# Grouped experts of a vision tower: token rows sorted by one-hot products on TensorE and gathered per block, in place of 68 scatters

## The chip, the cores and the metric

The kernel runs on one core of a Trainium2 chip. The metric is the device time of one execution in microseconds (us). Before the change it is 2419.18 us, the median of 3 runs (2417.32 to 2423.06).

Names used below: PE is TensorE, DVE VectorE, ACT ScalarE, POOL GpSimd. SP is the queue that issues the plain DMAs. POOL issues the indirect ones, each of which moves 128 rows to or from places that a list of indices gives.

## The reference

The program is a vision tower of nine stages on 16 items of 129 tokens of 192 numbers (T = 2064 tokens). The change lies in the third stage, a mixture of 16 experts. Each token picks 4 of them, and a shared expert is added:

```python
s_masked = jnp.where(gmask[:, :, None], s3, -jnp.inf).reshape(T, E)
_, idx = jax.lax.top_k(s_masked, TOPK_E)               # 4 of 16 experts
w = jnp.take_along_axis(orig_scores, idx, axis=1) * SCALE
w_full = jnp.zeros((T, E), xt.dtype).at[jnp.arange(T)[:, None], idx].add(w)
up = jax.nn.silu(jnp.einsum('td,edh->teh', xt, Wu) + bu)
gt = jnp.einsum('td,edh->teh', xt, Wg) + bg
act = up * gt * w_full[:, :, None]
y = jnp.einsum('teh,ehd->td', act, Wd) + w_full @ bd
sh = jax.nn.silu(xt @ sWu + sbu) * (xt @ sWg + sbg)    # shared expert
y = y + sh @ sWd + sbd
```

Two later stages are mixtures of experts as well (8 experts, 2 picked). They use the same helpers and keep the old way of sorting.

## The kernel before

Each stage is a series of blocks of code. In a block every engine has its own program in written order, semaphores tie them together, and the next block starts when all engines have ended this one. The grouped stage has three such blocks.

**route** (`route`) normalises the tokens, scores the experts and ranks them. Tokens lie in TC = 17 chunks: 16 of 128 tokens and a last one of 16. The normalised rows stand in `x_tok`, with four copies of each (ACT's `repeat`), since each copy carries its own number of the pick and its own weight in two further columns (ROW = 194). From the ranks DVE works out `pos`: the place of each of the 4 x 2064 picks in a list sorted by expert, in which each expert's part is padded to whole blocks of 128. There are NB = 80 blocks. `home` says which expert a block belongs to.

**dense** (`shared_mlp`) computes the shared expert on PE, ACT and DVE. Beside it POOL runs `scatter_rows`: for each chunk and each pick one indirect DMA that writes 128 rows of 776 bytes from `x_tok` to their places in `xs` in DRAM, 17 x 4 = 68 in all.

**mlp** (`expert_blocks`) takes the blocks. SP waits for all scatters and loads `rows` from `xs`, FETCH = 4 blocks to a DMA. For a block PE turns the rows (`turn_x`), multiplies by the expert's matrix (`climb`), turns the result (`turn_hid`) and multiplies by the second matrix (`descend`). DVE scales the result by the row's weight into `sent_rows`, a ring of RING = 4 tiles, and POOL writes it with one indirect DMA to the token's place in `z`, 80 in all. A tile of the ring may be written again when its DMA has landed (`sent`). At the end SP loads `z` back and the four picks of a token are added to `h`.

Since places of padding get no row, `embed_tokens` fills the three `xs` tensors with zeros and an index out of range at the start of the program.

Of the kernel before, what the change touches and what calls it, by code (L numbers as in the profile page):

```python
# [282 lines left out]
def embed_tokens(nc, dram, h, xn):  # L283
# [13 lines left out]
    with Stage(nc, "embed") as st:  # L297
# [32 lines left out]
        with st.block() as block:  # L330
            @block.sync
            def _(sp):
# [6 lines left out]
                for name, experts, k in ROUTED:  # L339
# [4 lines left out]
                sp.wait_ge(sem["emptied"], 16 * len(ROUTED))  # L344

# [438 lines left out]
def route(nc, dram, h, xn, name, E, k, extra, choose, prefetch, prefetched, x_tok, pos, pick, home, xn_used, epsilon=1e-5):  # L784
# [8 lines left out]
    with Stage(nc, name + "_route") as st:  # L793
# [65 lines left out]
        with st.block() as block:  # L859
            @block.sync  # L860
            def _(sp):
# [7 lines left out]
                for dst, src in prefetch:  # L869
                    sp.dma_start(dst, src).then_inc(prefetched, 16)  # L870

            @block.gpsimd
            def _(pool):
# [5 lines left out]
                pool.iota(x_tok[:, :, :, D:D + 1].bitcast(mybir.dt.int32), pattern=[[BLK, TC], [T, k], [0, 1]], base=0,  # L879
                          channel_multiplier=1).then_inc(consts, 1)  # L880
# [11 lines left out]
                          allow_small_or_imprecise_dtypes=True).then_inc(consts, 1)  # L892

# [49 lines left out]
            def _(act):  # L943
# [14 lines left out]
                def repeat(j):  # L958
# [3 lines left out]
                    for i in range(1, k):  # L962
# [20 lines left out]
            def _(dve):  # L983
# [95 lines left out]
                link(dve.tensor_copy(x_tok[:, :, :, D + 1].rearrange("p c j -> p j c"), pick[:, 0:k]))  # L1079
# [17 lines left out]
                link(dve.tensor_copy(pos[:], pos_f[:]))  # L1097
# [15 lines left out]

def scatter_rows(pool, name, x_tok, pos, xs, k, scattered):
# [9 lines left out]
def shared_mlp(nc, xn, name, units, bias, y, y_scale, w_full, w_down, ident, weights, scatter):  # L1124
# [4 lines left out]
    with Stage(nc, name + "_dense") as st:  # L1129
# [7 lines left out]
        y_ps = st.ps("y_ps", [BLK, 4 // per_bank, 512])  # L1137
        wt_ps = st.ps("wt_ps", [KW, 512]) if w_full is not None else None
# [17 lines left out]
        with st.block() as block:  # L1156
            @block.gpsimd
            def _(pool):
                scatter(pool)

            @block.tensor
            def _(pe):
# [27 lines left out]
                pe.wait_ge(loaded, count)  # L1190
                if w_full is not None:
# [54 lines left out]
            def _(dve):  # L1246
                dve.wait_ge(loaded, count)
# [13 lines left out]
def expert_blocks(nc, h, name, E, k, W, HID, pieces, act_fn, ones_row, up, down, weights, x_tok, home, xs, z, ident,  # L1261
                  scattered, scatter, y):
# [3 lines left out]
    NB = xs.shape[0] // BLK  # L1266
# [7 lines left out]
    with Stage(nc, name + "_mlp") as st:  # L1274
        rows = st.sb("rows", [BLK, 3, FETCH, ROW])
# [14 lines left out]
        rows_loaded = [st.sem(f"rows_loaded{i}") for i in range(3)]  # L1290
# [19 lines left out]

        with st.block() as block:
            @block.sync
            def _(sp):
                sp.wait_ge(scattered, 16 * TC * k)
                for q in range(NB // FETCH):
# [15 lines left out]
            def _(pool):  # L1331
# [5 lines left out]
                last_row = held_bound(pool, f"last_row_{name}", k * T - 1)  # L1337
                for b in range(NB):
                    q = b // FETCH
                    pool.wait_ge(rows_loaded[q % 3], 16 * (q // 3 + 1))  # L1340
# [3 lines left out]
                            ap=rows[:, q % 3, b % FETCH, D:D + 1].bitcast(mybir.dt.uint32), axis=0),  # L1344
# [12 lines left out]
            def _(pe):  # L1357
                def turn_x(b):
                    q = b // FETCH
                    pe.wait_ge(rows_loaded[q % 3], 16 * (q // 3 + 1))  # L1360
                    if b:
                        pe.wait_ge(xt_ready, b)
                    for m in range(2):
                        mm = pe.transpose(xt_ps[0:HALF, m * BLK:(m + 1) * BLK],
                                          rows[:, q % 3, b % FETCH, m * HALF:(m + 1) * HALF], ident[:])
# [82 lines left out]
            def _(dve):  # L1448
                for b in range(NB + 2):
# [12 lines left out]
                    if b >= 2:  # L1462
                        dve.wait_ge(y_done, b - 1)
                        if b - 2 >= RING:
                            dve.wait_ge(sent[(b - 2) % RING], 16 * ((b - 2) // RING))
                        q = (b - 2) // FETCH
                        dve.wait_ge(rows_loaded[q % 3], 16 * (q // 3 + 1))
                        dve.tensor_scalar(sent_rows[:, (b - 2) % RING, :], y_ps[:, 0:D],  # L1468
                                          rows[:, q % 3, (b - 2) % FETCH, D + 1:D + 2], None,
# [232 lines left out]
def grouped_experts(nc, dram, h, xn):  # L1702
# [3 lines left out]
    with Stage(nc, "grouped") as st:  # L1706
        r = routed_stage(nc, st, dram, "grouped", E, K, 0)
        up = st.sb("up", [HALF + 1, 2, E * 2 * HID])
# [2065 lines left out]
```

## Time and profile before

| | us |
|---|---|
| median of the runs | 2419.18 |
| profiled execution, its own time | 2420.87 |
| its span in the trace | 2419.1 |
| grouped stage: route | 187 to 249 |
| grouped stage: dense, with the scatters on POOL | 249 to 336.2 |
| grouped stage: mlp, the blocks | 340.6 to 490.9 |
| grouped stage: mlp, sums | 490.9 to 525.8 |

Over the whole span PE is busy for 83%, DVE 60%, POOL 49%, ACT 43%. Such a share is a mean over nine stages with different limits. For a change in one stage it says little: what matters is which engine the others wait for in that stage.

### The profile page before, as it was taken

The page shows a single profiled execution, that of the slowest core. Times are in us where ns is not written, and L with a number is a line of the kernel's source. Part 1 is how long each engine was busy: PE and PEld are TensorE (multiplying, and loading weights), DVE is VectorE, ACT ScalarE, POOL GpSimd, SP SyncE. Part 2 cuts the span into 40 slices and gives each one's busy share as a digit, 9 for nine tenths or more (in the row PEclk, how much of TensorE's full clock was granted, in tenths as well). Part 3 has the DMA queues.
Part 4 walks back from the last instruction along what each step waited for, and adds up shares of the span by engine and source line. Part 5 has one row for each costly group of instructions (what it writes and reads, how often), then busy time and mean ns, then how long its engine had stood idle before and what let it go on. Part 6 is the DMA issues. An engine that isn't in the chain of part 4 may idle for free. (4 is left out here: it accounts for less than half of the span.)

```text
span 2419.1 us, 31517 instructions
## 1 busy us (share of the span) xinstructions
PE 2001.4 (83%) x10068; PEld 1437.2 (59%) x10088; DVE 1442.8 (60%) x2432; ACT 1033.5 (43%) x2293; POOL 1181.2 (49%) x947
## 2 busy tenths in 40 slices
PE   7794639957999999999987879789996899917996
PEld 5583327735555655655643648655674677707995
DVE  6587114454999999999998565621244266541222
ACT  3213113316788888888884353311221133301220
POOL 1300655542899899899896551050143155242221
PEclk9895769968999999999999889789897999858997
DMA  7003123350111111111110000310122000151112
GB/s 292 12 1 88 66 75 109 96 153 36 36 53 47 43 53 41 49 53 36 54 54 18 28 13 1 93 53 1 52 68 83 12 1 1 30 173 49 39 38 85
DMA packets 76348, 138.34 MB, mean 57 GB/s; under 512 B 13761, under 2 KB 63136, under 8 KB 71261
## 3 DMA queue, kind: packets, MB, share of 16 engines
q1 hardware_dynamic: 62110, 110.81, 15.4%
q0 software_dynamic: 14080, 25.53, 3.1%
q8 instruction: 87, 1.43, 0.2%
q14 instruction: 71, 0.58, 0.1%
HBM read 93.04 MB, written 46.30 MB: 58 GB/s over the span
## 5 line engine op out<-in xcount | busy, mean ns | idle before, releaser
L2031 POOL TENSOR_TENSOR mamba_seen<-mamba_state,mamba_c_all 128x774 f32<-128x774 f32 x256 | 440.5, 1738 | 85.7 <-DVE mamba_state L2328 82.1
L2328 DVE TENSOR_TENSOR_SCAN mamba_state<-mamba_decay,mamba_inject_ps 128x774 f32<-128x774 f32 x256 | 450.0, 1758 | 1.9 <-ACT mamba_decay L2237 1.9
L2111 PE MATMUL mamba_y_ps<-mamba_seen,bimamba_ident 128*128 128x387 f32 x1024 | 376.3, 489 | 1.6 <-POOL mamba_seen L2031 1.5
L2237 ACT ACTIVATE mamba_decay<-mamba_dt,mamba_A 128x256 f32<-128x256 f32 x768 | 329.6, 499 | 10.6 <-DVE mamba_state L2328 9.0
L2314 DVE TENSOR_TENSOR mamba_inject_ps<-mamba_dtu,mamba_b_ps 128x774 f32<-128x774 f32 x256 | 248.0, 969 | 23.1 <-PE mamba_b_ps L2097 13.9
L2111 PEld LDWEIGHTS mamba_y_ps<-mamba_seen,bimamba_ident 128*128 128x128 f32 x1024 | 176.7, 192 | 86.6 <-POOL mamba_seen L2031 3.9
L3192 POOL TENSOR_TENSOR collab_keys<-collab_k_all,collab_mixing 108x1548 f32<-108x1548 f32 (+1 forms) x32 | 89.8, 2826 | 111.8 <-PE collab_s_ps L3479 58.5
L1571 POOL DMA_INDIRECT geluexp_z<-geluexp_mlp_sent_rows,geluexp_mlp_rows x40 | 53.0, 1325 | 151.1 <-DVE geluexp_mlp_sent_rows L1668 142.9
L2097 PE MATMUL mamba_b_ps<-mamba_parts,bimamba_sel 128*128 128x258 bf16 x256 | 71.9, 281 | 62.1 <-DVE mamba_inject_ps L2314 58.6
L1596 PE MATMUL geluexp_mlp_hid_ps<-geluexp_mlp_xt,geluexp_mlp_held 96*128 96x128 f32 x960 | 115.7, 278 | 0.0
L1342 POOL DMA_INDIRECT grouped_z<-grouped_mlp_sent_rows,grouped_mlp_rows x80 | 77.8, 972 | 77.3 <-DVE grouped_mlp_sent_rows L1468 58.4
L1596 PEld LDWEIGHTS geluexp_mlp_hid_ps<-geluexp_mlp_xt,geluexp_mlp_held 96*128 96x128 f32 x960 | 114.5, 195 | 0.0
L1342 POOL DMA_INDIRECT shared_z<-shared_mlp_sent_rows,shared_mlp_rows x40 | 38.9, 972 | 154.2 <-DVE shared_mlp_sent_rows L1468 152.1
L1454 DVE TENSOR_TENSOR grouped_mlp_hid<-grouped_mlp_hid_ps,grouped_mlp_s 128x128 f32<-128x128 f32 x80 | 23.3, 292 | 140.4 <-ACT grouped_mlp_s L1438 134.7
L1119 POOL DMA_INDIRECT grouped_xs<-grouped_x_tok,grouped_pos x68 | 65.9, 969 | 81.3 <-SPq L67 60.8
L2097 PEld LDWEIGHTS mamba_b_ps<-mamba_parts,bimamba_sel 128*128 128x128 bf16 x256 | 24.7, 97 | 128.3 <-DVE mamba_inject_ps L2314 115.5
L3479 PE MATMUL collab_s_ps<-collab_keys,collab_q_all 108*128 108x387 f32 (+1 forms) x256 | 95.9, 498 | 0.8 <-PEq L67 0.8
L1375 PE MATMUL grouped_mlp_hid_ps<-grouped_up,grouped_mlp_xt 96*128 (+1 forms) x320 | 90.2, 405 | 7.2 <-DVE grouped_mlp_hid L1454 4.4
L1644 ACT ACTIVATE geluexp_mlp_hid<-geluexp_mlp_hid_ps 128x768 f32<-128x768 f32 x40 | 32.4, 810 | 148.4 <-PE geluexp_mlp_hid_ps L1596 148.4
L1668 DVE TENSOR_SCALAR geluexp_mlp_sent_rows<-geluexp_mlp_y_ps,geluexp_mlp_rows 128x192 f32<-128x192 f32 x40 | 16.7, 418 | 125.5 <-PE geluexp_mlp_y_ps L1606 125.5
L1606 PE MATMUL geluexp_mlp_y_ps<-geluexp_down,geluexp_mlp_hid 128*128 x480 | 84.4, 326 | 0.0
L1256 DVE SCALAR_TENSOR_TENSOR shared_dense_hid<-shared_dense_gate_ps,shared_dense_s 128x512 f32<-128x512 f32 (+1 forms) x30 | 17.7, 588 | 110.6 <-PE shared_dense_gate_ps L1201 107.9
(776 smaller groups left out, 4621.5 us busy)
## 6 DMA issues: line engine op xcount, KB each, us to landing
mamba_c_all<-mamba_c SPq DMA_DIRECT2D x32, 1032.0 KB, 5.5
grouped_xs<-embed_empty SPq DMA_DIRECT2D x1, 7760.0 KB
grouped_mlp_rows<-grouped_xs SPq DMA_DIRECT2D x20, 388.0 KB
grouped_x_tok<-grouped_z SPq DMA_DIRECT2D x16, 384.0 KB, 6.4
geluexp_up<-in_geluexp_up SPq DMA_DIRECT2D x1, 4608.0 KB, 26.2
geluexp_down<-in_geluexp_down SPq DMA_DIRECT2D x1, 4608.0 KB, 36.9
shared_xs<-embed_empty SPq DMA_DIRECT2D x1, 3880.0 KB
geluexp_xs<-embed_empty SPq DMA_DIRECT2D x1, 3880.0 KB
```

Of the source, the lines that this page charges most:

```text
L1342: pool.indirect_dma_start(out=z, out_offset=bass.IndirectOffsetOnAxis(ap=rows[:, q % 3, b % FETCH, D:D + 1].bitcast(mybir.dt.uint32), axis=0),
L1375: mm = pe.matmul(hid_ps[:, b % 2, a, 0:part], xt[0:r, b % 2, j, :], up[0:r, j, ds(e * W + a * part, part)], start=(j == 0), stop=(j == 1))
L1596: mm = pe.matmul(hid_ps[:, b % 2, u // PER, (u % PER) * BLK:(u % PER + 1) * BLK], held[:, b % 2, j, u * 128:(u + 1) * 128], xt[:, b % 2, j ...
L1606: mm = pe.matmul(y_ps[:, b % 2, 0:D], hid[:, b % HIDS, u, :], down[:, ds(e * (U * D) + u * D, D)], start=(u == 0), stop=(u == U - 1))
L2031: pool.tensor_tensor(seen[:, s % SEEN_BUFS].rearrange("p (c n) -> p c n", c=IC), state[:, s % STATE_BUFS].rearrange("p (c n) -> p c n", c=IC),
L2097: pe.matmul(b_ps[:, 0:MT], sel[:, n, :], parts[:, t % PARTS_BUFS, :], start=True, stop=True).then_inc(sem["b_done"], 1)
L2111: mm = pe.matmul(y_ps[:, i, 0:PART], ident[:], seen[:, s % SEEN_BUFS, i * PART:(i + 1) * PART], start=False, stop=(n == STATES - 1))
L2237: ins = act.activation(decay[:, buf, c, :, a:b], by_item(dt[:, t % 2])[:, c, :, a:b], ACT.Exp, scale=A[:, back(t), c, n:n + 1])
L2314: dve.tensor_tensor(by_item(inject_ps[:, s % 2, 0:FLAT]), by_item(dtu[:, t % 2]), b_ps[:, 0:MT].rearrange("p (b n) -> p b n", b=MG).unsque ...
L2328: dve.tensor_tensor_scan(flat[0], flat[1], flat[2], 0.0, ALU.mult, ALU.add).then_inc(sem["scanned"], 1)
L3192: pool.tensor_tensor(keys[0:R[j], b % 2, j], k_all[0:R[j], j, item(b)].unsqueeze(1).broadcast_to([R[j], H, N]), mixing[0:R[j], j, :].unsqu ...
L3479: mm = pe.matmul(s_ps[:, i, 0:PER * N], q_all[0:R[j], j, patches(b)], keys[0:R[j], b % 2, j, i * PER:(i + 1) * PER, :].rearrange("p h n -> ...
```

## The change

In the grouped stage alone the rows are no longer scattered to `xs`. The tokens' rows are stored once, in order, to `stored` in DRAM, by 9 plain DMAs in route. What is sorted is only the index: for a chunk, `values` holds for each pick a row of 80 columns that is zero but at the pick's block, where it has the pick's number (and a second such row with its weight), and `hot` a row of 128 columns that is one at the pick's spot in the block. The product of the two, summed over all 17 chunks and 4 picks in one bank of PSUM (`found_ps`, 128 x 160), gives for each spot of each block which token comes there and with what weight. This happens at the head of the dense block: 8 operations of DVE for `values` and 1 for `hot` per chunk, 3 of POOL for `hot`, 4 products of PE. `read_index` then works out `source` (which token) and `target` (where the result goes). POOL gathers the rows of a block with one indirect DMA from `stored` by `source`, into the places of `x_tok` that the copies had: 40 blocks right behind the products, and each further block b + 40 in the mlp block, ahead of the scatter of block b. The filling of `xs` for this stage is dropped, and so are the copies in route.

```diff
+def spots_on_dve(dve, v, c, pick):
+    ...
+    for j in range(k):
+        block = v["block"][0:n, j, c:c + 1]
+        for i, value in enumerate((v["ids"][0:n, j, c:c + 1], pick[0:n, j, c:c + 1])):
+            dve.tensor_scalar(v["values"][0:n, c % HOT, j, i, :], v["blocks"][0:n], block, value, ALU.is_equal, ALU.mult)
+    for j in range(ON_POOL[k], k):
+        ins = dve.tensor_scalar(v["hot"][0:n, c % HOT, j, :], v["spots"][0:n], v["spot"][0:n, j, c:c + 1], None,
+                                ALU.is_equal)
+    ins.then_inc(v["spots_dve"], 1)
...
+def sum_spots(pe, v, c, found_ps):
+    ...
+    for j in range(k):
+        mm = pe.matmul(found_ps, v["hot"][0:n, c % HOT, j, :],
+                       v["values"][0:n, c % HOT, j].rearrange("p i b -> p (i b)"),
+                       start=(c == 0 and j == 0), stop=(c == TC - 1 and j == k - 1))
+    mm.then_inc(v["summed"], 1)
...
+def fetch_rows(pool, v, b, last_token):
+    i = (b // 2) % (v["G"] // 2)
+    pool.indirect_dma_start(out=v["rows"][b % v["G"]], out_offset=None, in_=v["stored"],
+                            in_offset=bass.IndirectOffsetOnAxis(ap=v["source"][:, b:b + 1], axis=0),
+                            bounds_check=last_token, oob_is_err=False).then_inc(v["rows_loaded"][i], 16)
...
             def _(pool):
-                scatter(pool)
+                if v:
+                    for c in range(TC):
+                        spots_on_pool(pool, v, c)
+                    fetch_first(pool, name, v)
+                else:
+                    scatter(pool)
...
                 pe.wait_ge(loaded, count)
+                if v:
+                    for c in range(TC):
+                        sum_spots(pe, v, c, found_ps)
...
             def _(dve):
+                if v:
+                    for c in range(TC):
+                        spots_on_dve(dve, v, c, pick)
+                    read_index(dve, v, found_ps)
                 dve.wait_ge(loaded, count)
...
                 for b in range(NB):
-                    q = b // FETCH
-                    pool.wait_ge(rows_loaded[q % 3], 16 * (q // 3 + 1))
+                    if v:
+                        if b + v["G"] < NB:
+                            pool.wait_ge(xt_done, b + 1)
+                            fetch_rows(pool, v, b + v["G"], last_token)
+                    else:
+                        rows_here(pool, b)
                     pool.wait_ge(y_ready, b + 1)
```

`v["G"]` is 40. `ON_POOL[4]` is 3 and `HOT`, the ring of the one-hot tiles, is 3.

On POOL, in the dense block, the 68 scatters to `grouped_xs` stood alone; a row of the listing is a line, an operation, what it writes and reads, and how often it comes in a row.

```order
-L1157 UNCONDITIONAL_BRANCH
-L1119 DMA grouped_xs<-grouped_x_tok,grouped_pos 10240x194 x68
+L1281 UNCONDITIONAL_BRANCH
+L1163 TENSOR_SCALAR grouped_hot<-grouped_spots,grouped_spot 128x128 x48
+L1163 TENSOR_SCALAR grouped_hot<-grouped_spots,grouped_spot 16x128 x3
+L1218 DMA grouped_x_tok<-grouped_stored,grouped_source 128x192 x40
```

In their place stand 51 small operations that must be done before the index is known, and 40 gathers behind them.

On POOL, in the mlp block, the 80 scatters to `grouped_z` followed one another; here are the first rows of the block.

```order
-L1330 UNCONDITIONAL_BRANCH
-L1333 MEMSET grouped_mlp_xt 1x512
-L1342 DMA grouped_z<-grouped_mlp_sent_rows,grouped_mlp_rows 8256x192 x80
-L1353 TENSOR_TENSOR grouped_mlp_half_sum<-grouped_x_tok 128x768 x4
-L1353 TENSOR_TENSOR grouped_mlp_half_sum<-grouped_x_tok 16x192
+L1483 UNCONDITIONAL_BRANCH
+L1486 MEMSET grouped_mlp_xt 1x512
+L1218 DMA grouped_x_tok<-grouped_stored,grouped_source 128x192
+L1500 DMA grouped_z<-grouped_mlp_sent_rows,grouped_target 8256x192
+L1218 DMA grouped_x_tok<-grouped_stored,grouped_source 128x192
+L1500 DMA grouped_z<-grouped_mlp_sent_rows,grouped_target 8256x192
```

Now a gather stands ahead of each of the first 40 scatters; the last 40 scatters follow one another as before.

On DVE, ahead of the dense block's own work, the changed kernel has for each chunk nine operations, and behind the last chunk the reading of the index, of which these are the rows.

```order
L1180 TENSOR_SCALAR grouped_hot<-grouped_spots,grouped_spot 16x128
L1201 COPY grouped_weight<-grouped_dense_found_ps 128x80
L1202 TENSOR_SCALAR grouped_gone<-grouped_dense_found_ps 128x80
L1203 TENSOR_SCALAR grouped_row<-grouped_dense_found_ps 128x80
L1205 TENSOR_SCALAR grouped_over<-grouped_dense_found_ps 128x80 x3
L1207 TENSOR_TENSOR grouped_gone<-grouped_row,grouped_gone 128x80
L1210 TENSOR_TENSOR grouped_row<-grouped_row,grouped_over 128x80 x3
L1212 CAST grouped_source<-grouped_row 128x80
L1213 CAST grouped_target<-grouped_gone 128x80
L1392 SCALAR_TENSOR_TENSOR grouped_dense_hid<-grouped_dense_gate_ps,grouped_s_bias,grouped_dense_s 128x512 x4
```

Before, the last of these rows (then line 1256) was DVE's first work in the block.

## Rows read from the trace of the kernel before

**Rows 1.** Page, costliest groups: line, engine, operation, count | busy us, mean ns | idle before.
```profile
L1342 POOL DMA_INDIRECT grouped_z<-grouped_mlp_sent_rows,grouped_mlp_rows x80 | 77.8, 972 | 77.3 <-DVE grouped_mlp_sent_rows L1468 58.4
L1119 POOL DMA_INDIRECT grouped_xs<-grouped_x_tok,grouped_pos x68 | 65.9, 969 | 81.3 <-SPq L67 60.8
```

**Rows 2.** Busy time by stretch: dense, its tail, the gap, the blocks.
```profile
core 0: us, PE busy (x) PEld busy (x) DVE busy (x) ACT busy (x) POOL busy (x), PEclk, DMA share, GB/s
249.00:291.30 42.30, 39.87 (x125) 20.48 (x125) 3.24 (x5) 10.43 (x28) 31.70 (x33) 0.82 0.22 74
291.30:336.20 44.90, 0.00 (x0) 0.00 (x0) 0.00 (x0) 0.00 (x0) 34.20 (x37) 0.50 0.21 73
336.20:340.60 4.40, 0.01 (x1) 0.04 (x1) 0.00 (x0) 0.00 (x0) 0.51 (x1) 0.50 0.53 157
340.60:490.90 150.30, 139.72 (x720) 108.64 (x720) 66.23 (x240) 48.42 (x160) 76.93 (x80) 0.97 0.31 92
```

**Rows 3.** Timeline at the head of dense: start us, length us, instruction.
```profile
249.00 1.01 PE L1169 MATMUL grouped_dense_wt_ps<-grouped_ident,grouped_w_full 128*17 128x128 f32 x4 [9.65 <-PEq L67]
249.85 1.18 POOL L1119 DMA_INDIRECT grouped_xs<-grouped_x_tok,grouped_pos  x1 [60.83 <-SPq L67]
```

**Rows 4.** Timeline from the last scatter to the first turned block.
```profile
335.31 0.84 POOL L1119 DMA_INDIRECT grouped_xs<-grouped_x_tok,grouped_pos  x1 [0.30 <-issue]
336.19 0.52 POOL L1333 MEMSET grouped_mlp_xt<- 1x512 f32 x1
337.30 1.50 SPq L1319 DMA_DIRECT2D grouped_mlp_rows<-grouped_xs  x3
340.59 0.63 PE L1364 MATMUL grouped_mlp_xt_ps<-grouped_ident,grouped_mlp_rows 128*96 128x128 f32 x2 [49.66 <-DMA grouped_mlp_rows<-grouped_xs]
```

**Rows 5.** Waits of the grouped stage: waiter <- awaited: us, times, longest.
```profile
POOL grouped_z L1342 <- DVE grouped_mlp_sent_rows L1468: 58.4, 45, 14.7
PE grouped_mlp_xt_ps L1364 <- DMA grouped_mlp_rows<-grouped_xs: 49.7, 1, 49.7
```

**Rows 6.** Instructions on the ring: ns min/median/max, first and last start us.
```profile
L1468 DVE TENSOR_SCALAR grouped_mlp_sent_rows<-grouped_mlp_y_ps,grouped_mlp_rows x80: 407/408/418, 350.2 to 489.6; 128x192 f32<-128x192 f32 x80
L1342 POOL DMA_INDIRECT grouped_z<-grouped_mlp_sent_rows,grouped_mlp_rows x80: 971/972/989, 351.4 to 490.8; - x80
```

**Rows 7.** Timeline: the last two scatters of results.
```profile
489.49 0.97 POOL L1342 DMA_INDIRECT grouped_z<-grouped_mlp_sent_rows,grouped_mlp_rows  x1 [0.32 <-issue]
490.78 0.97 POOL L1342 DMA_INDIRECT grouped_z<-grouped_mlp_sent_rows,grouped_mlp_rows  x1 [0.32 <-issue]
```

**Rows 8.** The 68 scatters of rows; then the landing of the result scatters.
```profile
L1119 POOL DMA_INDIRECT grouped_xs<-grouped_x_tok,grouped_pos x68: 842/973/1178, 249.8 to 335.3; - x68
...
DMA to landing us min/median/max: 2.1/2.3/4.1
```

**Rows 9.** Timeline in a later stage: a scatter beside a copy on DVE.
```profile
2202.64 0.96 DVE L1655 COPY geluexp_mlp_held<-geluexp_up 96x1536 f32 x1 [0.34 <-issue]
2203.09 1.37 POOL L1571 DMA_INDIRECT geluexp_z<-geluexp_mlp_sent_rows,geluexp_mlp_rows  x1 [17.22 <-DVE geluexp_mlp_sent_rows L1668]
```

**Rows 10.** Groups by shape, nearest to the one-hot operations.
```profile
L475 DVE TENSOR_SCALAR embed_diag<-embed_ones,embed_taps 96x96 f32<-96x96 f32 x7 | 1.3, 260 | 4.3 <-DMA embed_point_w<-in_embed_point_w 4.3
...
L2003 POOL TENSOR_SCALAR mamba_high<-mamba_high,mamba_consts 128x774 f32<-128x774 f32 x15 | 33.4, 2229 | 0.0
...
L2492 POOL TENSOR_SCALAR quant_xs<-quant_xs 96x688 f32<-96x688 f32 x6 | 6.7, 1109 | 0.5
```

**Rows 11.** Chain that ended last, in a later stage at full clock.
```profile
2204.75 1.95 PE geluexp_mlp_y_ps L1606 x12
2206.70 2.68 PE geluexp_mlp_hid_ps L1596 x24
```

**Rows 12.** Busy time in two later stretches, for the granted clock (PEclk).
```profile
1250.00:1300.00 50.00, 35.76 (x128) 18.67 (x129) 49.34 (x40) 36.40 (x73) 42.61 (x25) 1.00 0.14 43
1400.00:1450.00 50.00, 35.92 (x190) 21.63 (x191) 35.09 (x34) 25.98 (x47) 21.47 (x19) 0.82 0.06 15
```

**Rows 13.** Busy time in the second half of embedding.
```profile
50.00:76.80 26.80, 16.13 (x63) 10.56 (x61) 19.05 (x25) 13.18 (x28) 6.32 (x6) 0.87 0.00 1
```

More of the change, by code:

```diff
@@ L961, in repeat @@
                     act.wait_ge(normed, j + 1)
-                    for i in range(1, k):
+                    for i in range(1, 1 if inverse else k):
                         act.activation(x_tok[0:n, c0:c0 + cn, i, 0:D], x_tok[0:n, c0:c0 + cn, 0, 0:D], ACT.Copy)
@@ L1111, in held_bound, with inverse_tiles @@
     return pool.snap(register, min_val=0, max_val=bound)
+HOT = 3
+ON_POOL = {2: 1, 4: 3}
+def inverse_tiles(nc, st, dram, name, E, k, ring, x_tok):
+    NB = slots_of(E, k)
+    return dict(k=k, NB=NB, G=ring, stored=dram[name + "_stored"],
+                ids=st.sb("ids", [BLK, k, TC]), block=st.sb("block", [BLK, k, TC]), spot=st.sb("spot", [BLK, k, TC]),
+                spots=st.sb("spots", [BLK, BLK]), blocks=st.sb("block_row", [BLK, NB]),
+                hot=st.sb("hot", [BLK, HOT, k, BLK]), values=st.sb("values", [BLK, HOT, k, 2, NB]),
+                gone=st.sb("gone", [BLK, NB]), row=st.sb("row", [BLK, NB]), over=st.sb("over", [BLK, k - 1, NB]),
+                source=st.sb("source", [BLK, NB], mybir.dt.uint32), target=st.sb("target", [BLK, NB], mybir.dt.uint32),
+                weight=st.sb("weight", [BLK, NB]), rows=[x_tok[:, i % 16, 1 + i // 16, 0:D] for i in range(ring)],
+                x_stored=st.sem("x_stored"), counted=st.sem("counted"), spots_pool=st.sem("spots_pool"), spots_dve=st.sem("spots_dve"),
+                summed=st.sem("summed"), index_step=st.sem("index_step"), index_ready=st.sem("index_ready"),
+                rows_loaded=[st.dma_sem(f"rows_loaded{i}") for i in range(ring // 2)])
@@ new lines, in spots_on_pool @@
+def spots_on_pool(pool, v, c):
+    n = chunk_rows(c)
+    if c == 0:
+        pool.wait_ge(v["counted"], 2)
+    if c >= HOT:
+        pool.wait_ge(v["summed"], c - HOT + 1)
+    for j in range(ON_POOL[v["k"]]):
+        ins = pool.tensor_scalar(v["hot"][0:n, c % HOT, j, :], v["spots"][0:n], v["spot"][0:n, j, c:c + 1], None,
+                                 ALU.is_equal)
+    ins.then_inc(v["spots_pool"], 1)
+def spots_on_dve(dve, v, c, pick):
+    n = chunk_rows(c)
+    k = v["k"]
+    if c == 0:
+        dve.wait_ge(v["counted"], 2)
+    if c >= HOT:
+        dve.wait_ge(v["summed"], c - HOT + 1)
+    for j in range(k):
[4 more added lines that the diff above has]
+        ins = dve.tensor_scalar(v["hot"][0:n, c % HOT, j, :], v["spots"][0:n], v["spot"][0:n, j, c:c + 1], None,
+                                ALU.is_equal)
+    ins.then_inc(v["spots_dve"], 1)
@@ L1114, in scatter_rows, with fetch_first @@
+def fetch_first(pool, name, v):
+    last_token = held_bound(pool, f"last_token_{name}", T - 1)
+    pool.wait_ge(v["x_stored"], 16 * len(TPAIRS))
+    pool.wait_ge(v["index_ready"], 1)
+    for b in range(v["G"]):
+        fetch_rows(pool, v, b, last_token)
+    return last_token
 def scatter_rows(pool, name, x_tok, pos, xs, k, scattered):
@@ L1289, in expert_blocks @@
         one_ready = st.sem("one_ready")
-        rows_loaded = [st.sem(f"rows_loaded{i}") for i in range(3)]
+        rows_loaded = [] if v else [st.sem(f"rows_loaded{i}") for i in range(3)]
         xt_done = st.sem("xt_done")
@@ L1313, in _ @@
             def _(sp):
-                sp.wait_ge(scattered, 16 * TC * k)
-                for q in range(NB // FETCH):
+                if not v:
+                    sp.wait_ge(scattered, 16 * TC * k)
+                for q in range(0 if v else NB // FETCH):
                     if q >= 3:
@@ L1809 @@
 ROUTED = (("grouped", 16, 4), ("shared", 8, 2), ("geluexp", 8, 2))
+SCATTERED = tuple(r for r in ROUTED if r[0] not in ("grouped",))
 INNER = 2 * D
```

107 lines of the change are left out of this document (84 added, 23 removed).

## The prediction

> **What bounds the kernel now.** The page names POOL's two groups of indirect DMAs in this stage: 68 of rows and 80 of results, each 0.97 us on POOL [rows 1]. To see which of them anyone waits for, I cut the stage into stretches [rows 2]. In the first, 249 to 291.3, PE computes the shared expert (39.9 of 42.3 us busy). In the next, 291.3 to 336.2, PE, DVE and ACT do nothing at all and only POOL works: it is still scattering. So up to 336 the stage is bound by POOL, and the dense part is hidden beside it. The waits say the same: PE's longest in the stage, 49.7 us, is for the first rows [rows 5]. From 340.6 to 490.9 PE is busy for 139.7 of 150.3 us and POOL for 76.9, and POOL waits 58.4 us for DVE's `sent_rows` [rows 2, 5]: the blocks are bound by the chain through PE, and POOL has room.
>
> Three numbers carry the sum. A scatter of rows costs (335.3 - 249.8) / 67 = 1.276 us from start to start, 0.97 busy and 0.30 idle with nothing to wait for [rows 4, 8]. Two result scatters back to back stand 1.29 us apart [rows 7]. A block takes (489.6 - 350.2) / 79 = 1.765 us [rows 6].
>
> **What a gather costs.** The trace has no gather. From both sides: the shortest scatters, of the last chunk's 16 rows, take 0.84 us + 0.30 = 1.14 [rows 4, 8]; eight times the rows add only 0.13, so almost all of it is fixed cost of an issue on POOL. One beside a copy of DVE takes 1.37 + 0.30 = 1.67 [rows 9]. A gather hands POOL the same 128 indices and rows of 768 bytes against 776, so I take the ordinary scatter, 1.276, and call it c. No row excludes a cheaper one, since the direction differs; that is a rival.
>
> **The front: route and dense.** Route loses the copies on ACT and two small operations of DVE and gains three; DVE's chain sets its end, and I cost it at 0 (a small operation is some 0.2 to 0.3 us, so within 0.5 either way). The 9 stores land while DVE still ranks. The dense block starts at 249.0 [rows 3], as before.
>
> Then the products, S. PE has 17 x 4 products of 160 columns. In full precision a product is two instructions: 12 of 192 columns take 1.95 us at full clock, 0.163 each [rows 11], so 0.136 for 160 columns, 8 x 0.136 = 1.09 us a chunk, and twice that, 2.2, at the lower clock of 1.2 GHz. DVE has 9 operations a chunk. Seven of 96 columns take 1.3 us together, (1.3 - 0.26) / 6 = 0.17 to 0.18 from start to start and 0.26 each if nothing overlaps [rows 10]. POOL has three of 128 columns; its nearest rows give 1.6 ns and 2.9 ns a column [rows 10], so some 0.3 us each, 0.9 a chunk. If DVE and POOL never get in each other's way, a chunk costs DVE's 9 x 0.18 = 1.6 us, and S = 28 us. If their operations exclude one another, and DVE's lose their overlap, it costs 9 x 0.26 + 0.9 = 3.3, and S = 56. The trace has a case of getting in the way: a scatter that starts inside a copy of DVE takes 1.37 us instead of 0.97 [rows 9]. I take 2.6 us a chunk, S = 44.
>
> The Trainium skill (SBUF — State Buffer, Who interferes with whom) says that a `tensor_scalar` of DVE in a 2-port mode and a GpSimd operation hold a shared port for the whole instruction, and the second blocks. By that rule S lies at the upper end, 56, and my sum would be 12 us longer; the longer scatter agrees with it, and no row shows a stream of small operations.
>
> Reading the index: 12 dependent operations of DVE at 0.26, 3 us. Then 40 gathers, 40 x 1.276 = 51.0 us. PE's dense part (41 us) runs beside them and ends sooner, so it is hidden; if gathers were under 1 us each, it would be the dense part that ends the block. The next block needs the 0.5 us memset and some 0.3 of handover, but no load of `xs`, which cost 4.4 us [rows 2, 4]. First turned block: 249.0 + 44 + 3 + 51.0 + 0.8 = 347.8, against 340.6: **+7.2 us**. The scatters that are gone (68 x 1.276 = 86.8) have been traded for 44 + 3 + 51.
>
> **The blocks.** POOL's queue is in order. For each of the first 40 blocks it now issues a gather and a scatter, 1.276 + 1.29 = 2.57 us, against the 1.765 us that PE needs. What is queued behind the gather is the scatter; for it waits DVE, whose ring of four is full until `sent` has counted, and behind DVE PE. So these blocks run at POOL's pace. The first gather lies in the 10 us in which the first result is not ready. From the scatter of block 0 to that of block 39: 39 x 2.57 = 100.1 us. It lands 1.0 + 2.3 us later [rows 7, 8], which frees the tile of block 43, and the 36 blocks behind it need 36 x 1.765 = 63.5. Together 166.9 us, against 139.4 before (489.6 - 350.2, [rows 6]): **+27.5 us**. The gathers are not late themselves: 40 blocks of lead are 100 us.
>
> The filling dropped from embedding is hidden: after 50 us no DMA moves and the stage goes on to 76.8 [rows 13]. 0. The sums at the end stay as they are. 0.
>
> **Sum.** 2420.9 (the profiled execution, 1.7 us above the median of the runs) + 7.2 + 27.5 = 2455.6; as a median 2453.9, so **2454 us**, 1.4% slower. In terms of c and S the change is worth 79 c + S - 110.
>
> **The rivals.**
> - *The gather is cheap on POOL, and the kernel is faster.* The place is POOL's issue slot. With S = 44 the sum is zero at c = 0.84 us. At c = 0.6 it is -18.6 us, 2400 us. For it: the trace has no gather, and the 0.97 us are of scatters alone. Against it: scatters of three sizes all lie between 1.14 and 1.28.
> - *The products stage is blocked at each step*, S = 56: 2466 us. For it rows 9 and the skill's rule; against it, DVE could run ahead by the ring of three.
> - *They don't disturb each other*, S = 28: 2438 us. This and my forecast are one mechanism.
> - *PE's clock falls in the first 40 blocks.* Its share there is 1.765 / 2.57 of what it was, 0.93 x 0.69 = 64%. A stretch at 72% busy had the full clock (1.00), another at 72% had 0.82 [rows 12]. A block's own PE work is about 4 x 0.22 + 2 x 0.163 + 3 x 0.11 = 1.5 us by [rows 11], 3.0 at 1.2 GHz, 0.45 over POOL's pace: at most 40 x 0.45 = 18 us more, 2472 us.
> - *No difference*: c near 0.84, or S short and c near 1.0, where what is lost in the blocks is won back in front.
>
> **How the numbers follow.** The forecast with S from 28 to 56 holds 0.70, the blocked extreme beyond it 0.06, the falling clock 0.08, the cheap gather 0.13, no difference 0.03. Differences of 0.2%, 5 us, are about what the runs can tell. The range leaves out the cheap gather and no difference, and reaches from 2430 (S = 28 and c at 1.17, near the shortest scatters) to 2473 (the clock). Slower 0.84, within 0.2% 0.03, faster 0.13.
>
> **What would show it.** In the profile after: 40 gathers some 1.28 us apart behind the products, with PE idle for some 10 us before the first turned block near 348; in the first 40 blocks POOL with a busy share near 0.76 and hardly a wait, PE waiting for DVE or DVE for the scatter's DMA; `sent_rows` 2.57 us apart, then 1.77. The time of the products is seen from the first one-hot to the copy out of `found_ps`: 44 us, 28 to 56. What would make the prediction wrong: gathers under 0.9 us, or a PE that goes on at 1.77 us a block beside them.

## The result and the profile after

The changed kernel takes 2456.6 us, the median of 4 runs (2454.9 to 2458.4), against 2419.5 (2417.3 to 2423.1): ratio 1.0150, 95% interval 1.0134 to 1.0166. It is slower by 1.5%. Two of the twelve executions of e11 below, at 2816.9 and 11189.2 us, are left out of its ratio. In the profiled executions the span is 2452.9 us against 2419.1, +33.8.

The page's groups show on POOL 80 gathers where there were 68 scatters, each a little longer (1.01 us against 0.97), and result scatters that wait 31.9 us for DVE in place of 58.4 [rows 1].

```profile
L1500 POOL DMA_INDIRECT grouped_z<-grouped_mlp_sent_rows,grouped_target x80 | 80.1, 1001 | 45.3 <-DVE grouped_mlp_sent_rows L1625 31.9
L1218 POOL DMA_INDIRECT grouped_x_tok<-grouped_stored,grouped_source x80 | 81.1, 1014 | 32.5 <-issue 22.9
```

Busy time by stretch, with columns as in [rows 2]: products and index; the 40 gathers; the blocks with gathers between; the other blocks.

```profile
250.80:294.70 43.90, 30.79 (x147) 25.90 (x148) 41.46 (x165) 2.56 (x3) 31.39 (x51) 0.83 0.00 1
294.70:345.80 51.10, 37.59 (x115) 19.80 (x113) 3.24 (x5) 7.87 (x25) 39.18 (x40) 0.71 0.27 74
345.80:457.00 111.20, 87.81 (x396) 62.06 (x397) 36.41 (x128) 27.37 (x90) 79.91 (x79) 0.95 0.26 69
457.00:526.50 69.50, 63.32 (x325) 47.92 (x324) 31.25 (x112) 20.94 (x70) 42.48 (x44) 0.99 0.14 44
```

In the first, DVE works all the time (41.5 of 43.9 us): the products go at its pace. In the third PE, which was the bound of the blocks with 93% busy, is down to 79%. In the last it is at 91% again. The places where the stages meet, in order of time: the index's first copy, the first and the last gather ahead of the blocks, the first turned block.

```profile
291.50 0.24 DVE L1201 COPY grouped_weight<-grouped_dense_found_ps 128x80 f32<-128x80 f32 x1 [1.50 <-PE grouped_dense_found_ps L1191]
...
294.73 1.26 POOL L1218 DMA_INDIRECT grouped_x_tok<-grouped_stored,grouped_source  x1 [7.70 <-DVE grouped_target L1213]
...
345.79 1.00 POOL L1218 DMA_INDIRECT grouped_x_tok<-grouped_stored,grouped_source  x1 [0.30 <-issue]
346.83 0.52 POOL L1486 MEMSET grouped_mlp_xt<- 1x512 f32 x1
...
347.45 0.64 PE L1521 MATMUL grouped_mlp_xt_ps<-grouped_ident,grouped_x_tok 128*96 128x128 f32 x2 [13.82 <-POOL grouped_mlp_xt L1486]
```

The first turned block comes at 347.45 against 340.59 [rows 4], and PE stood idle for 13.8 us ahead of it, until POOL had issued its 40 gathers. The instructions on the ring, to be read beside [rows 6], with what DVE waits for:

```profile
L1625 DVE TENSOR_SCALAR grouped_mlp_sent_rows<-grouped_mlp_y_ps,grouped_weight x80: 407/417/420, 356.0 to 524.9; 128x192 f32<-128x192 f32 x80
L1500 POOL DMA_INDIRECT grouped_z<-grouped_mlp_sent_rows,grouped_target x80: 982/1006/1028, 356.7 to 525.6; - x80
its engine sat idle before it (us, times) until:
  DMA grouped_z<-grouped_mlp_sent_rows,grouped_target: 55.4, 33
```

From the first to the last `sent_rows` it takes 168.9 us against 139.4. DVE waits 55.4 us in 33 pieces for a tile of the ring, that is for a result scatter to land. POOL in the middle of these blocks has no such wait; each instruction begins 0.30 us behind the end of the last, and from the first result scatter (356.68) to the 40th (460.17) they stand 103.5 / 39 = 2.65 us apart, never further than 2.66:

```profile
399.13 1.02 POOL L1500 DMA_INDIRECT grouped_z<-grouped_mlp_sent_rows,grouped_target  x1 [0.31 <-issue]
400.46 1.02 POOL L1218 DMA_INDIRECT grouped_x_tok<-grouped_stored,grouped_source  x1 [0.31 <-PE grouped_mlp_xt_ps L1521]
401.79 1.02 POOL L1500 DMA_INDIRECT grouped_z<-grouped_mlp_sent_rows,grouped_target  x1 [0.30 <-issue]
403.12 1.02 POOL L1218 DMA_INDIRECT grouped_x_tok<-grouped_stored,grouped_source  x1 [0.31 <-issue]
```

So the time went to two places: +6.9 us up to the first turned block, of which some 1 us is a later start of the dense block (POOL's first instruction in it stands at 250.80, against 249.85 in [rows 3]), and +29.5 in the blocks. The whole stage starts 1.6 us later in this execution; counted from there the way to the first turned block is 5.3 us longer. The way from the first turned block to the first `sent_rows` is 1.0 us shorter than before and the last scatter follows its rows 0.5 us sooner; that gives +34.8 at the last scatter (525.6 against 490.8 in [rows 7]). The rest of the program is 1.0 us shorter in this execution, which makes +33.8.

### The profile page after: what moved, and what is told of

Read it like the earlier page. It is cut to its first block and busy times, and to the rows that moved or that the text cites. A ratio compares the mean times of both kernels' runs of the same rounds, so it can differ in the third digit from the quotient of the medians.

```text
span 2452.9 us, 31895 instructions
## 1 busy us (share of the span) xinstructions
PE 2041.6 (83%) x10204; PEld 1462.1 (60%) x10224; DVE 1486.0 (61%) x2598; ACT 1022.5 (42%) x2266; POOL 1230.5 (50%) x1012
## 5 line engine op out<-in xcount | busy, mean ns | idle before, releaser
L2472 DVE TENSOR_TENSOR mamba_inject_ps<-mamba_dtu,mamba_b_ps 128x774 f32<-128x774 f32 x256 | 248.1, 969 | 23.2 <-PE mamba_b_ps L2255 14.0
L2255 PE MATMUL mamba_b_ps<-mamba_parts,bimamba_sel 128*128 128x258 bf16 x256 | 71.9, 281 | 61.9 <-DVE mamba_inject_ps L2472 58.4
L1500 POOL DMA_INDIRECT grouped_z<-grouped_mlp_sent_rows,grouped_target x80 | 80.1, 1001 | 45.3 <-DVE grouped_mlp_sent_rows L1625 31.9
L1218 POOL DMA_INDIRECT grouped_x_tok<-grouped_stored,grouped_source x80 | 81.1, 1014 | 32.5 <-issue 22.9
L2228 PE MATMUL mamba_work_ps<-mamba_upad,mamba_diag 128*128 128x258 f32 x336 | 80.0, 380 | 0.0
```

Of the source, the lines that this page charges most:

```text
L1500: pool.indirect_dma_start(out=z, out_offset=bass.IndirectOffsetOnAxis(ap=target_row(b), axis=0), in_=sent_rows[:, b % RING, :], in_offset= ...
L2255: pe.matmul(b_ps[:, 0:MT], sel[:, n, :], parts[:, t % PARTS_BUFS, :], start=True, stop=True).then_inc(sem["b_done"], 1)
L2472: dve.tensor_tensor(by_item(inject_ps[:, s % 2, 0:FLAT]), by_item(dtu[:, t % 2]), b_ps[:, 0:MT].rearrange("p (b n) -> p b n", b=MG).unsque ...
```

## The experiments

Ratios are to the kernel before, run beside each on the same chip; its medians lay between 2419.5 and 2422.0 us, so differences of 2 us between times in microseconds say nothing. The changed kernel's ratio is 1.0150. Since the start of the stage differs by up to 4 us from one execution to the next, the profiles are compared by three lengths within the stage: S from DVE's first operation of the products to the copy out of `found_ps`; the front, from there to the first turned block; the loop, from the first `sent_rows` to the last. All are of one profiled execution each. In e3 and e4 blocks 40 to 79 multiply rows that are not theirs, so their output is not the reference's.

| | lead | S | front | loop | ratio (95% interval) |
|---|---|---|---|---|---|
| changed kernel | 40 | 40.7 | 56.0 | 168.9 | 1.0150 (1.0134 to 1.0166) |
| e1, lead 32 | 32 | 40.6 | 45.5 | 175.8 | 1.0121 (1.0104 to 1.0138) |
| e2, lead 20 | 20 | 40.7 | 44.4 | 187.0 | 1.0171 (1.0154 to 1.0188) |
| e3, no gathers in the loop | 40 | 40.6 | 55.9 | 136.9 | 1.0009 (1.0000 to 1.0019) |
| e4, 16 rows each in the loop | 40 | 40.9 | 56.0 | 164.1 | 1.0119 (1.0102 to 1.0136) |
| e5, no bound on gathers | 40 | 40.6 | 53.9 | 166.6 | 1.0130 (1.0113 to 1.0147) |
| e6, all one-hots on DVE | 40 | 47.4 | 56.2 | 168.7 | 1.0189 (1.0172 to 1.0206) |
| e7, wide operations | 40 | 40.2 | 55.9 | 168.8 | 1.0154 (1.0137 to 1.0171) |
| e8, the same as e7, lead 30 | 30 | 41.0 | 44.4 | 177.6 | 1.0124 (1.0104 to 1.0144) |
| e9, the same as e7, one one-hot on POOL | 40 | 33.2 | 55.9 | 168.9 | 1.0129 (1.0111 to 1.0148) |
| e10, wide, one one-hot on POOL, no bound, lead 30 | 30 | 33.2 | 44.4 | 174.8 | 1.0076 (1.0061 to 1.0092) |

**What sets the pace of the blocks.** First the lead:

```diff
-        v = inverse_tiles(nc, st, dram, "grouped", E, K, 40, r["x_tok"])
+        v = inverse_tiles(nc, st, dram, "grouped", E, K, 32, r["x_tok"])
```

> The changed kernel with a lead of 32 blocks in place of 40. Theory (POOL's issuing sets the pace): 8 gathers fewer ahead of the first turned block, 8 x 1.309 = 10.5 us earlier there (near 337.0); 8 blocks more at the pace of a gather and a scatter, 2.64 against 1.765, 7.0 us longer in the loop. Net -3.5 us, about 2453. Rival (the blocks are slow for another reason than the gathers between them, such as the traffic or TensorE's clock): the front is won and the loop stays at 169 us, -10.5 us, 2446.

Measured: 2452.6 us. The front is 10.5 us shorter and the loop 6.9 us longer, both as POOL's pace gives them. The rival, a loop that stays at 169, is out.

The same line with 20:

> A lead of 20 blocks. Theory: the gathers end near 320.6 and are no longer last; TensorE's dense part, which ended at 333.6, is. First turned block near 335, 12.5 us earlier; 20 blocks more at 2.64 in place of 1.765, +17.5. Net +5, about 2461.5. Rival (the pace of the blocks does not hang on the gathers): -12.5 us, 2444. A third outcome, rows that are late with so short a lead, would show as a wait of TensorE for the gathered rows and give more than 2465.

Measured: 2463.6 us, 2 more than expected. The loop is 18.1 us longer (17.5 expected). The front no longer shrinks with the gathers: 44.4 us from the copy to the first turned block, with 12 gathers fewer than in e1 only 1.1 less. Here TensorE's dense part ends last. A lead near 31 is where the two meet, and the choice of 40 cost some 4 us. PE's wait for late rows did not show up.

Then the gathers in the loop left out:

```diff
                         if b + v["G"] < NB:
                             pool.wait_ge(xt_done, b + 1)
-                            fetch_rows(pool, v, b + v["G"], last_token)
...
-    engine.wait_ge(v["rows_loaded"][(b // 2) % pairs], 32 * (b // 2 // pairs + 1))
+    engine.wait_ge(v["rows_loaded"][(b // 2) % pairs], 32)
```

> The 40 gathers within the blocks are left out; blocks 40 to 79 multiply the rows of blocks 0 to 39 again, so the output of these is not the reference's. All else stays, the wait of POOL for the turned block too. Theory: the 80 blocks run at TensorE's pace again, 1.765 each, 139 to 141 us from the first to the last scaled rows against 168.9, so 28 to 30 us less in all, about 2428. Rival (ring, landing or clock hold the blocks): less than 10 us back, 2447 or more.

Measured: 2423.9 us, 33 us less than the changed kernel, and within 0.2% of the kernel before. The ring's instruction, and what its engine waits for (line numbers are one lower here):

```profile
L1624 DVE TENSOR_SCALAR grouped_mlp_sent_rows<-grouped_mlp_y_ps,grouped_weight x80: 408/408/419, 356.7 to 493.6; 128x192 f32<-128x192 f32 x80
L1499 POOL DMA_INDIRECT grouped_z<-grouped_mlp_sent_rows,grouped_target x80: 982/982/1027, 357.9 to 494.6; - x80
its engine sat idle before it (us, times) until:
  PE grouped_mlp_xt_ps L1520: 28.8, 20
  DVE grouped_mlp_sent_rows L1624: 28.5, 38
  issue: 12.1, 22
  PE grouped_mlp_y_ps L1549: 1.3, 2
```

The wait for the landing scatter, 55.4 us in the changed kernel, has left the list. From the first `sent_rows` to the last it takes 136.9 us, 1.733 a block: 2.5 us less than before, where the loads of `xs` ran beside them (whether these are the reason was not tried). This run shows the cause directly: 40 gathers between the scatters cost 32 us.

Is it the issue or the rows that costs?

```diff
-    pool.indirect_dma_start(out=v["rows"][b % v["G"]], out_offset=None, in_=v["stored"],
-                            in_offset=bass.IndirectOffsetOnAxis(ap=v["source"][:, b:b + 1], axis=0),
+    pool.indirect_dma_start(out=v["rows"][b % v["G"]][0:n], out_offset=None, in_=v["stored"],
+                            in_offset=bass.IndirectOffsetOnAxis(ap=v["source"][0:n, b:b + 1], axis=0),
...
-                            fetch_rows(pool, v, b + v["G"], last_token)
+                            fetch_rows(pool, v, b + v["G"], last_token, 16)
```

> The 40 gathers within the blocks move 16 rows each in place of 128; of blocks 40 to 79 the other 112 rows are those of an earlier block, so the output differs there. Theory (the cost is that of an issue on POOL, not of the rows): by the scatters of 16 rows, 0.13 to 0.17 us less each, 5 to 7 us in all, about 2450.5. Rival (what costs is moving rows, or DMA engines shared with the result scatters): most of the 29.5 us comes back, about 2430.

Measured: 2449.6 us, the loop 4.8 us shorter. POOL in the same stretch:

```profile
398.41 1.02 POOL L1500 DMA_INDIRECT grouped_z<-grouped_mlp_sent_rows,grouped_target  x1 [0.30 <-issue]
399.73 0.91 POOL L1218 DMA_INDIRECT grouped_x_tok<-grouped_stored,grouped_source  x1 [0.30 <-issue]
400.95 1.02 POOL L1500 DMA_INDIRECT grouped_z<-grouped_mlp_sent_rows,grouped_target  x1 [0.31 <-issue]
```

Sixteen rows take 0.91 us of POOL, 128 take 1.02. With an eighth of the rows the loop gets back 4.8 of the 32 us: most of the cost is there with 16 rows as with 128, so it is that of issuing an indirect DMA at all. The rival (the moving of rows) would have given back most of the 32.

Does POOL pay for the bound on the index?

```diff
-                            bounds_check=last_token, oob_is_err=False).then_inc(v["rows_loaded"][i], 16)
+                            ).then_inc(v["rows_loaded"][i], 16)
```

> The gathers without the bound on their index (the index is between 0 and 2063 anyway); the result scatters keep theirs. Theory (the cost is a fixed part of each issue): gathers 1.31 us apart as before, no change, 2456. Rival (POOL pays for comparing 128 indices): each gather shorter by 0.1 to 0.3 us, 8 to 24 us in all over 80 gathers, 2432 to 2448.

Measured: 2453.0 us. The gathers ahead of the blocks take 0.95 us in place of 1.00, so the truth lies between the theory (nothing) and the rival (0.1 us or more): 0.05 us each, 4.4 us over front and loop together (2.1 and 2.3).

**What sets S.** The timeline of the changed kernel, within a chunk, first DVE's instructions (start us, length us):

```profile
262.69 0.28 DVE L1180 TENSOR_SCALAR grouped_hot<-grouped_spots,grouped_spot 128x128 f32<-128x128 f32 x1
262.88 0.31 DVE L1178 TENSOR_SCALAR grouped_values<-grouped_block_row,grouped_block,grouped_ids 128x80 f32<-128x80 f32 x1
263.12 0.31 DVE L1178 TENSOR_SCALAR grouped_values<-grouped_block_row,grouped_block,grouped_pick 128x80 f32<-128x80 f32 x1
263.35 0.44 DVE L1178 TENSOR_SCALAR grouped_values<-grouped_block_row,grouped_block,grouped_ids 128x80 f32<-128x80 f32 x1
263.71 0.32 DVE L1178 TENSOR_SCALAR grouped_values<-grouped_block_row,grouped_block,grouped_pick 128x80 f32<-128x80 f32 x1
```

And POOL's, three one-hots of a chunk in a row each:

```profile
262.12 1.86 POOL L1163 TENSOR_SCALAR grouped_hot<-grouped_spots,grouped_spot 128x128 f32<-128x128 f32 x3
264.53 1.94 POOL L1163 TENSOR_SCALAR grouped_hot<-grouped_spots,grouped_spot 128x128 f32<-128x128 f32 x3 [0.56 <-PE grouped_dense_found_ps L1191]
```

The step of a `values` is 0.23 us (263.12 to 263.35), and now and then 0.36 (263.35 to 263.71). POOL's three one-hots take 1.9 us. All four on DVE:

```diff
-ON_POOL = {2: 1, 4: 3}
+ON_POOL = {2: 1, 4: 0}
```

The rest of the edit drops POOL's count of its one-hots and TensorE's wait for it.

> All four one-hot operations of a chunk on DVE, none on POOL. Read from the profile after: the operations of `values` stand 0.232 us apart and the one of `hot` takes 0.19, in the last chunk too, where POOL is idle; in the other chunks three of nine have 0.125 more. Theory (DVE's own pace bounds the products, each POOL operation adds 0.13 to it): 8 x 0.232 + 4 x 0.19 = 2.62 us a chunk in place of 2.43, steps of 0.36 gone, S = 44 in place of 40.7, +3 us, 2459.5. Rival (the shared access is what costs): DVE's steps fall to 0.18, 2.2 us a chunk, S = 37, -4 us, 2452.5.

Measured: 2466.0 us, more than either. The steps of 0.36 are gone and the small ones stay at 0.23; from the first one-hot (254.8) to the last (297.5) it is 16 chunks of 2.63 and three steps, which is the 2.62 a chunk that was expected. But S is 47.4. Two things were left out: behind the last chunk comes what the changed kernel has too, 1.5 us until TensorE is through, and here this is 2.6 us, as TensorE's last products ran slow:

```profile
292.61 1.35 PE L1195 MATMUL grouped_dense_found_ps<-grouped_values,grouped_hot 128*128 128x160 f32 x8 [1.28 <-DVE grouped_hot L1183]
295.24 2.34 PE L1195 MATMUL grouped_dense_found_ps<-grouped_values,grouped_hot 128*128 128x160 f32 x8 [1.28 <-DVE grouped_hot L1183]
297.84 2.50 PE L1195 MATMUL grouped_dense_found_ps<-grouped_values,grouped_hot 16*128 16x160 f32 x8 [0.26 <-DVE grouped_hot L1183]
```

The same eight instructions take 1.35 us and then 2.34 and 2.50. The granted clock is 1.00 over the first of these lines (292.61 to 293.96), 0.54 over the second and 0.50 over the third: TensorE had fallen to its lower clock of 1.2 GHz. S is 6.7 us longer than in the changed kernel, the median 9.4; the rest lies outside the lengths compared here: in this execution the stage starts 2.2 us later. Steps of 0.23 us with POOL silent are what DVE needs for such an operation; POOL's one-hots, though they stretch some of its steps, are worth having.

Fewer, wider operations:

```diff
+    dve.tensor_tensor(v["same"][0:n, c % 2], v["blocks"][0:n].unsqueeze(1).broadcast_to([n, k, NB]),
+                      v["block"][0:n, :, c:c + 1].broadcast_to([n, k, NB]), ALU.is_equal).then_inc(v["same_done"], 1)
...
+    for i, value in enumerate((v["ids"], pick)):
+        ins = dve.tensor_tensor(v["values"][0:n, c % HOT, :, i, :], v["same"][0:n, c % 2],
+                                value[0:n, 0:k, c:c + 1].broadcast_to([n, k, v["NB"]]), ALU.mult)
```

> `values` of a chunk made by three operations of 320 columns (one comparison for all four picks, one product with the numbers, one with the weights) in place of eight of 80; one-hots and all else as in the changed kernel, lead 40. Theory (DVE's count of small operations sets S): some 0.4 us each, 3 x 0.4 + 0.19 + 0.4 = 1.8 us a chunk in place of 2.43, S = 30 to 31, so 10 us less, 2446.5. POOL's three one-hots, 1.9 us a chunk, then become the bound of a chunk, S = 33, if they keep 0.63 us: 2449. Rival (TensorE bounds S: its products of a chunk take up to 2.4 us at the low clock): no change, 2456.

Measured: 2457.8 us, no gain. The theory (2446.5, or 2449 with POOL as the bound) missed by 9 us or more. DVE's operations are about as short as expected (0.40 to 0.5 from start to start), but the bound moved to POOL, and POOL got slower. By shape, products only:

```profile
L1165 POOL TENSOR_SCALAR grouped_hot<-grouped_spots,grouped_spot 128x128 f32<-128x128 f32 x48 | 37.0, 790 | 60.0 <-SPq L67 60.0
L1207 PE MATMUL grouped_dense_found_ps<-grouped_values,grouped_hot 128*128 128x160 f32 x128 | 25.1, 351 | 23.2 <-POOL grouped_hot L1165 23.2
```

POOL's mean one-hot is 0.79 us against 0.63 in the changed kernel, and PE's 23.2 us of waiting are all for POOL. The rival (TensorE sets S) gives the same time, and is ruled out by this wait and by the next run. POOL's one-hots fall into two sorts: 33 of the 51 take 0.59 to 0.60 us, the other 18 take 0.9 to 1.6. With one of the four on POOL and the rest on DVE (`ON_POOL[4]` = 1, on top of the wide operations):

> The wide operations of the last experiment with only one one-hot of a chunk on POOL and three on DVE, lead 40. There POOL's three one-hots stood 0.73 us apart, slower than beside the small operations (0.61), and set S = 40.2. Theory (whichever of DVE and POOL needs longer for a chunk sets S): DVE 0.41 + 0.40 + 0.40 + 3 x 0.19 + 0.13 = 1.9 us, POOL 0.75 us, S = 34 to 35, 6 us less than the changed kernel, about 2450.5. Rival (TensorE, whose products stood at the low clock, sets it): S stays near 40, 2456.

Measured: 2452.2 us; S falls to 33.2, somewhat under what was expected, and front and loop stay. Of these 7.5 us the profiled execution is shorter by 4.0 only; behind the last result scatter, where the kernel is the same, it is 3.3 us longer. TensorE is not the bound of S. POOL and DVE beside each other in this kernel:

```profile
261.99 0.66 POOL L1165 TENSOR_SCALAR grouped_hot<-grouped_spots,grouped_spot 128x128 f32<-128x128 f32 x1 [0.42 <-PE grouped_dense_found_ps L1207]
...
267.55 1.91 POOL L1165 TENSOR_SCALAR grouped_hot<-grouped_spots,grouped_spot 128x128 f32<-128x128 f32 x1 [1.19 <-PE grouped_dense_found_ps L1207]
```

**Together.** The wide operations with all three one-hots left on POOL and a lead of 30:

> The same with a lead of 30 blocks. Theory: gathers ahead of the first turned block 13.1 us shorter, as long as TensorE's dense part ends before them (it moves forward with S too); loop 10 x 0.875 = 8.8 us longer; 4 us less than with a lead of 40, about 2443. It stays slower than the kernel before, as POOL's chain is still 30 + 3 + 160 x 1.31 = 243 us against 151 us of TensorE's blocks.

Measured: 2452.9 us, 4.9 less than with 40, and 10 more than expected, since the wide operations had not brought their gain. The loop is 8.8 us longer, as expected, and the front 11.5 us shorter, not 13.1: with 44.4 us it is TensorE's again. With S 0.8 longer that makes 1.9 us less within the stage; the rest of the 4.9 is not in it. Then wide operations, one one-hot on POOL, no bound on the gathers, a lead of 30:

> Everything that shortened something, together: wide operations, one one-hot on POOL, no bound on the gathers, a lead of 30. From the changed kernel's 2456.5: S -6, bound 80 x 0.05 = -4, lead -4: about 2442.5. Still slower than the kernel before, by 22 us, since 160 indirect DMAs at 1.28 stand where 148 stood and S comes on top; the rival would be that the parts hide one another (TensorE's dense part ends last ahead of the blocks), and the sum is near 2447.

Measured: 2440.5 us, 16 us less than the changed kernel, and still slower than the kernel before by 0.61 to 0.92%. In the profile the parts give 7.5 (S) + 11.6 (front) - 5.9 (loop) = 13.2 us, and the profiled execution was the longest of the six (2435.3 to 2445.2). The rival's mechanism came true, though not its 2447: POOL waits for the end of the dense block here, and from the copy on the front is 44.4 us once more:

```profile
325.32 0.95 POOL L1234 DMA_INDIRECT grouped_x_tok<-grouped_stored,grouped_source  x1 [0.30 <-issue]
329.33 0.52 POOL L1502 MEMSET grouped_mlp_xt<- 1x512 f32 x1 [3.07 <-POOLq L67]
```

**The kernel before, by the same saving.** Its 68 scatters have a bound that is never needed either:

```diff
-                                    in_=x_tok[0:n, c, j, :], in_offset=None, bounds_check=last_place,
-                                    oob_is_err=False).then_inc(scattered, 16)
+                                    in_=x_tok[0:n, c, j, :], in_offset=None).then_inc(scattered, 16)
```

> The kernel before, whose scatters of rows (not those of results) drop the bound on an index that is always in range, in all three stages of experts. Theory (the bound costs 0.05 us of POOL per DMA, as with the gathers): 68 scatters of the grouped stage stand 1.23 apart in place of 1.276, the first turned block comes 3.4 us earlier, 2417 or up to 3 us less where the two later stages wait for theirs too: ratio 0.9985 to 0.9975. Rival (only a gather pays for the bound): no change.

Measured: ratio 0.9998 (0.9986 to 1.0009), no change. The scatters are shorter by 0.013 us (compare [rows 8]), not by 0.05; over 68 of them that is 1 us, less than these runs can tell:

```profile
L1118 POOL DMA_INDIRECT grouped_xs<-grouped_x_tok,grouped_pos x68: 835/960/1178, 252.9 to 337.4; - x68
```

No version here beats the kernel before.

## Why the prediction held, and which of its terms were off

The sign and the mechanism held: the index and 40 gathers ahead of the blocks, then 40 blocks at POOL's pace of a gather and a scatter. That the sum came within 3 us, 2454 forecast and 2456.6 measured, is in part luck, since errors in its terms cancel. Against the profile, term by term:

- **A gather**, 1.276 us forecast. Measured 1.309 ahead of the blocks ((345.79 - 294.73) / 39; the first step is 1.56, the others 1.30). The rival of a cheap gather, c under 0.84, is out: even 16 rows take 0.91 busy and 0.30 idle in the loop. (The prediction says that the scatters of the kernel before all lie between 1.14 and 1.28 us; its own result scatters stand 1.29 apart.)
- **The products**, S = 44 forecast, 40.7 measured, but by errors that cancel. An operation of `values` steps by 0.23 us, not 0.18, and it does so in e6 with POOL silent; the row of 96 columns that I took is one product with one scalar, `values` is a comparison and a product with a scalar each. (That the second operation makes the difference is not tried by itself; a comparison alone on 128 columns steps by 0.19.) POOL's one-hot takes 0.63 us, twice my 0.3, and never less than 0.59 (e7): going by the column from the far wider mamba and quant rows was too low. Against that the two engines hardly exclude each other: in a chunk some three of nine steps have 0.13 us more, 0.4 us in all, where I had put 1.0 over the lower extreme. By the Trainium skill (SBUF — State Buffer, Who interferes with whom), a `tensor_scalar` of DVE in a 2-port mode and GpSimd's work block one another, which would have given my upper end, 56. The small operations do not show that: DVE steps by 0.23 and at times 0.36 us beside one-hots of 0.63 us on POOL. The same section says that a DVE instruction with two inputs in SBUF contends with a GpSimd instruction that reads SBUF; e7 and e9 agree, where POOL's one-hot beside the wide `tensor_tensor` takes up to 1.60 and 1.91 us in place of 0.63.
- **The index** 3 us forecast, 3.2 measured from the copy to the first gather. **The front**: first turned block forecast for 347.8, seen at 347.45, with PE idle for 13.8 us ahead of it rather than 10, since the dense part ended at 333.6. That it came so close is luck: S was 3.3 us shorter than forecast, but the products began at 250.8 and not at 249.0, and 39 steps between gathers were 0.033 us longer each, 1.3 us.
- **The blocks**: 166.9 us forecast, 168.9 measured. The pair of gather and scatter is 2.65 us (1.33 each), not 2.57, so from the scatter of block 0 to that of block 39 it takes 103.5 us, not 100.1. The 0.7 us from the first `sent_rows` to its scatter had no term. Against that the `sent_rows` that needs this scatter's tile, that of block 43, comes 2.7 us behind it, not 3.3, and the 36 blocks from there take 62.1 us, not 63.5. Both take 1.02 us on POOL when they alternate, where scatters alone take 0.98 (e3) and gathers alone 1.00. POOL's busy share in 345.8 to 457 is 79.9 / 111.2 = 0.72, and 0.77 once the first results are there.
- **PE's clock** hardly fell in these blocks. It was granted 0.95 from 345.8 to 457. It is 0.50, which is 1.2 GHz, from the first turned block up to 354.1 (in the kernel before up to 349.6; PE had stood idle ahead of both), and once more for 3.4 us from 395.1 to 398.5; otherwise it is 1.00, the full 2.4 GHz. The result scatters keep their 2.65 us through that fall, so it cost nothing. PE's busy share is 79% there, above the 64% that I had worked out; whether the rest is work or instructions that are counted as busy while they wait, the trace does not tell.
- **Costs put at nothing**: the filling of `xs`, the stores and the sums. From the stage's first instruction to DVE's first of the products it takes 62.3 us, against 62.1 to PE's first of the dense block before, so route costs nothing either. The stage starts 1.6 us later in this execution, but it starts anywhere from 187.1 to 190.8 in the eleven profiles of changed kernels, and at 190.4 in e11, which keeps the filling. Nothing is to be explained there.

Why it did not win, in the same terms: in the kernel before 68 indirect DMAs are on the path, and the 80 of the blocks are hidden behind PE. The changed kernel issues 160, with the index ahead of them all, and half of the gathers share POOL's queue with the scatters of the same blocks. Even with POOL never idle from the start of the products it would need 40.7 + 3.2 + 160 x 1.32 = 255 us, an estimate from the rows above; the kernel before takes 241 us from its first scatter (249.85 [rows 3]) to its last (490.8 [rows 7]). S = 33.2 still leaves 248. Without the bounds and with a lead of 30, at the steps of e10 (30 gathers at 1.25, 50 pairs at 2.60, 30 scatters at 1.29), the same estimate is 33.2 + 3.2 + 206 = 243 us, close to 241. But POOL is idle while it waits for TensorE's dense part and for the first result: from DVE's first operation of the products to the last scatter e10 takes 262.6 us, and the changed kernel 274.9.

## What to carry to other kernels

Count the indirect DMAs that an engine's queue must issue along the path, and multiply by some 1.3 us: here it hardly mattered whether each moved 16 rows or 128. A transfer moved from one stage into the next is free only if its *issuing engine* has room there at the pace of that stage: POOL was 51% busy in the blocks before, and with one more DMA for each it needed 2.65 us a block where PE needs 1.765. Where a lead is bought by work up front, find the two slopes and the point at which another engine ends last; here a block of lead costs 0.43 us above 31 (1.31 in front less 0.88 in the loop), and each one taken away below 31 costs some 0.9.

## What the runs showed of the hardware

- The cost of an indirect DMA on POOL, busy time without the 0.30 us between two: gather of 128 rows 1.00 (the first of a series 1.26), without a bound on the index 0.95; between scatters 1.02, and 0.91 with 16 rows; scatter of 128 rows 0.97, without a bound 0.96.
- A `tensor_scalar` of 128 x 128 float32 on POOL takes 0.63 us beside small DVE operations, beside `tensor_tensor` of DVE with 320 columns 0.79 on average with three of them a chunk (e7) and 1.10 with one (e9), and single ones up to 1.91. On DVE it steps by 0.19.
- On DVE a `tensor_tensor` of 320 columns steps by 0.40 us, a `tensor_scalar` with two operations on 80 columns by 0.23, and the same on 16 partitions by 0.23 too.
- Eight product instructions of 160 columns take 1.35 us or 2.3 to 2.5 us within one kernel (e6), at a granted clock of 1.00 and of 0.54 and 0.50 over these very instructions.
